# First tile's graph layer computed between the counted tiles of the prepare stage, second tile's products placed behind the first scores of the memory stage

**Profile.** How to read it: one execution, slowest core, us unless ns; L and a number is a source line. 1 busy time by engine, 2 the same in 40 slices (tenths; PEclk the granted TensorE clock), 3 DMA queues, 4 the chain that set the end, 5 groups by cost and what they waited for, 6 DMA issues and landing times. The chain is left out here.

```text
span 2271.8 us, 31704 instructions
## 1 busy us (share of the span) xinstructions
PE 1956.3 (86%) x10158; PEld 1136.7 (50%) x10163; DVE 1392.1 (61%) x3965; ACT 800.4 (35%) x1923; POOL 773.3 (34%) x849
## 2 busy tenths in 40 slices
PE   7997887988987987977688979699999884999997
PEld 4343443343433443332145434488888644777675
DVE  5883498898898898898661253478787633111111
ACT  0011244444444444333222220377777420222221
POOL 0000377777777777777400000111111000221221
PEclk9998999998998999999898989899999995999999
DMA  4001399999999999999810370733522142333451
GB/s 154 12 29 72 140 393 405 396 398 404 398 403 398 396 402 400 391 396 395 323 56 1 118 245 0 222 108 114 146 94 85 36 190 84 107 110 111 113 183 28
DMA packets 142942, 480.32 MB, mean 211 GB/s; under 512 B 16606, under 2 KB 17278, under 8 KB 142560
## 3 DMA queue, kind: packets, MB, share of 16 engines
q0 software_dynamic: 99952, 353.16, 41.2%
q1 hardware_dynamic: 42864, 125.60, 16.8%
HBM read 446.58 MB, written 32.11 MB: 211 GB/s over the span
## 5 line engine op out<-in xcount | busy, mean ns | idle before, releaser
L489 POOL DMA_INDIRECT m_ring<-in_table,m_rows_at x640 | 652.1, 1019 | 257.5 <-issue 142.0
L854 PE MATMUL m_acc<-m_ring,m_diag 64*64 64x512 f32 x2560 | 423.9, 665 | 129.9 <-ACT m_diag L663 129.8
L549 DVE CUSTOM_DVE_ANT_0 m_ring<-m_ring,m_coming,m_part 128x512 f32<-128x512 f32 x640 | 442.6, 748 | 42.8 <-DMA m_ring<-in_table,m_rows_at 33.1
L854 PEld LDWEIGHTS m_acc<-m_ring,m_diag 64*64 64x64 f32 x2560 | 132.8, 144 | 385.9 <-ACT m_diag L663 293.2
L663 ACT ACTIVATE m_diag<-m_eye,m_inner 128x64 f32<-128x64 f32 x640 | 222.0, 347 | 278.6 <-DVE m_inner L549 278.3
L1931 PEld LDWEIGHTS e_psU<-e_rowsT,x_w 128*128 128x128 f32 x1472 | 170.7, 195 | 14.2 <-issue 14.2
L1931 PE MATMUL e_psU<-e_rowsT,x_w 128*128 128x128 f32 x1472 | 171.1, 278 | 2.9 <-DMA x_w<-in_we 1.8
L1423 DVE TENSOR_TENSOR a_pT<-a_psT,a_pT 128x512 fp32r<-128x512 f32 (+1 forms) x240 | 139.9, 598 | 40.2 <-ACT a_pT L1458 37.5
L1940 PE MATMUL e_psY<-x_w,e_hT 128*128 128x512 f32 x368 | 161.7, 592 | 0.0
L1458 ACT ACTIVATE a_pT<-a_psT 128x512 fp32r<-128x512 f32 (+1 forms) x240 | 122.7, 528 | 97.4 <-PE a_psT L1357 97.4
L1332 POOL DMA_DIRECT2D a_q<-qk_parts x80 | 43.1, 540 | 295.5 <-PE a_psS L1346 295.1
(11 more groups left out here) (330 smaller groups left out, 2729.2 us busy)
## 6 DMA issues: line engine op xcount, KB each, us to landing
x_w<-in_we SPq DMA_DIRECT2D x16, 2048.0 KB, 10.7
xnT<-edge_log_counts SPq DMA_DIRECT2D x40, 640.0 KB, 3.9
m_ring<-in_table,m_rows_at POOLq DMA_INDIRECT x640, 6.4
qk_parts<-p_parts SPq DMA_DIRECT2D x32, 320.0 KB, 4.1
a_k<-qk_parts SPq DMA_DIRECT2D x32, 320.0 KB, 9.5
edge_log_counts<-p_log_cnt SPq DMA_DIRECT2D x10, 640.0 KB, 6.2
a_q<-qk_parts POOLq DMA_DIRECT2D x80, 64.0 KB, 2.1
edge_counts<-cnt SPq DMA_DIRECT2D x10, 320.0 KB, 2.2
```

The lines of the kernel that those rows point to most:

```text
L489: pool.indirect_dma_start(ring[:, slot, :], None, ins["table"], bass.IndirectOffsetOnAxis(rows_at[:, h, k:k + 1], 0)).then_inc(s_land[slot ...
L549: dve.tensor_tensor_reduce(ring[:, slot, 0:D], ring[:, slot, 0:D], coming[:, t % 2, :], part[:, b, k:k + 1], 0.0, ALU.mult, ALU.add, inner ...
L854: mm = pe.matmul(acc[to, i, :], diag[rows, h % 2 * TOPK + k, :], ring[rows, nth % RING, D:2 * D], start=h == 0 and k < 2, stop=h == HEADS ...
```

**Timings so far.**

| | us |
|---|---|
| median of 3 runs | 2265.46 (2265.28 to 2266.74) |
| the profiled execution, its own time | 2273.55 |
| its span | 2271.8 |
| prepare stage, up to its barrier | 0 to about 199.9 |
| memory stage, before its first gather | 199.9 to 260.50 |
| PE busy over the span | 1956.3 (86%) |
| DVE busy | 1392.1 (61%) |
| ACT busy | 800.4 (35%) |

**Reference program.**

```python
xn = _layernorm(x, axis=-1)                                  # x: 1250 nodes x 512
# graph layer: mean over the sources of a node's edges (20000 edges, sorted by dst)
neigh_mean = segment_sum(xn[edge_src], edge_dst) / maximum(deg, 1.0)[:, None]
h = xn @ W_self.T + neigh_mean @ W_neigh.T + bias
gnn = layernorm(h) * gamma + beta
# mix: first_term + second_term
mix = mean(xn @ W_v.T, axis=nodes) + xn @ (theta_X.T @ XW_v) / (n * sqrt(d))
x = x + gnn + mix
# memory: 8 heads, each picks 8 of 65536 rows of a table by two top-8 searches in 256 keys
q = layernorm(x) @ Wq + bq
s1, s2 = q1 @ keys[:, 0].T, q2 @ keys[:, 1].T
w_d, w_u = w_down[indices], w_up[indices]
x = x + sum_k relu(x_norm . w_d) * softmax(scores) * w_u
```

**Patch.** In the prepare stage PE, ACT and DVE also compute tile 0's graph layer without its bias, into `h_sum`: the own rows are turned behind tile 0's count, the counts behind tiles 1 and 2, the ten neighbour products run behind tile 3, the turning of their result behind tile 4, and the eight products with `ws` and `wn` behind tile 6. All of this shares the two banks of `psT` with the products, numbered 0 to 15 in the order of PE (`bank(n)`). The mean now shares a gap with product 4, and products 6 and 7 share the last. The counts of tiles 0 and 1 are kept as floats in `cnt_f`, so the memory stage loads counts from tile 2 on. The ones matrix for the mean becomes a single column with the rows as weights: four products of one column for a tile in place of one of 512. The clearing zeros are gone; the first turn of each counting loop is written out and its first chunk starts the sum. DVE's loop over the tiles is written out, and the mean is added behind tile 6's one-hots, not ahead of them.

In the memory stage PE begins with `mixed(0)` alone, DVE with the layer sum from `h_sum`. Tile 1's neighbour products, its turned rows and its three groups of products stand behind `scores(0)`, and its layer sum on DVE behind `tops(2)` in the loop.

The diff, cut to its core:

```diff
+MEAN = 10
...
-        xmean, xbar, ones = sb("xmean", [P, D]), sb("xbar", [P, KC, P]), sb("ones", [P, P])
+        xmean, xbar, ones = sb("xmean", [P, KC]), sb("xbar", [P, KC, P]), sb("ones", [P, P])
...
-            dve.tensor_scalar(many_u[:, :], bounds_f[:, 3, :], 1.0, 1.0, ALU.max, ALU.add)
+            dve.tensor_scalar(many_u[:, :], bounds_f[:, 3, :], 3.0, 1.0, ALU.max, ALU.add)
...
+            def first_degrees():
+                dve.wait_ge(s["cnt_out"], 1)
+                dve.tensor_scalar(rdeg[:, :], deg[:, 0:1], 1.0, None, ALU.max)
+                dve.drain()
+                dve.reciprocal(rdeg[:, :], rdeg[:, :]).then_inc(s["rdeg"], 1)
+
+            def add_mean():
+                dve.wait_ge(s["w"], 48)
+                dve.wait_ge(s["made"], MEAN + 1)
+                dve.tensor_tensor(beta[:, :], beta[:, :], psT[:, MEAN % 2, :], ALU.add).then_inc(s["added"], 1)
+                dve.drain()
+                dve.tensor_tensor(c.x[:, :, :], c.x[:, :, :], beta[:, :].unsqueeze(1).to_broadcast([P, NT, D]), ALU.add)
+
+            for t in range(NT):
+                one_hots(t, t % 2)
+                if t == 2:
+                    first_degrees()
+                elif t == 6:
+                    add_mean()
...
-            act.activation(xmean[:, :], psT[:, 1, :], ACT.Copy, scale=1.0 / N).then_inc(s["xmean"], 1)
+            act.activation(xmean[:, :], psT[:, 1, 0:KC], ACT.Copy, scale=1.0 / N).then_inc(s["xmean"], 1)
             for i, n in enumerate((3, 1, 2)):
                 act.wait_ge(s["flip"], max(2, i + 1))
                 act.activation(gram[:, n, 0:n * P], FLIP[n], ACT.Copy).then_inc(s["flipped"], 1)
+            act.wait_ge(s["xmean"], 1)
+            for k in range(KC):
...
             counts(0)
-            act.wait_ge(s["made"], 1)
-            act.activation(xbar[:, :, :], psT[:, 0, :].rearrange("p (k n) -> p k n", k=KC), ACT.Copy).then_inc(s["kept"], 1)
-            product(0)
-            for t in range(1, KC):
-                counts(t)
-                product(t)
-            counts(KC)
-            for t in range(KC + 1, NT - 1):
-                counts(t)
-                product(t - 1)
-            counts(NT - 1)
+            act.activation(cnt_f[:, :], C2[0][:, 0:NP], ACT.Copy).then_inc(s["cnt_f"], 1)
+            keep_product(0, 0)
+            keep_turned(1, own)
+            counts(1)
+            keep_piece(2, 0)
+            keep_piece(3, 1)
+            keep_product(4, 1)
+            counts(2)
+            keep_piece(5, 2)
+            act.wait_ge(s["cnt_out"], 2)
+            act.activation(cnt_f[:, :], cnt16[:, 1, :], ACT.Copy).then_inc(s["cnt_f"], 1)
+            keep_product(6, 2)
+            act.wait_ge(s["cnt_f"], 2)
+            counts(3)
+            keep_near(7)
+            counts(4)
+            keep_product(8, 3)
+            keep_turned(9, nearT)
+            counts(5)
+            keep_product(11, 4)
+            counts(6)
...
-                mm = pe.matmul(psT[:, 1, :], ones[:, :], x, start=t == 0, stop=t == NT - 1)
+                for m in range(KC):
+                    mm = pe.matmul(psT[:, 1, m:m + 1], x[:, m * P:(m + 1) * P], ones[:, 0:1], start=t == 0 and m == 0, stop=t == NT - 1,
+                                   skip_group_check=True)
...
-                for a, n in CHUNKS:
-                    pe.matmul(C2[b][:, a:a + n], zero[:, 0:P], zero[:, 0:n], start=True, stop=True, skip_group_check=True)
-                with pe.Fori(0, many) as i:
+                for j in range(4):
+                    pe.wait_ge(s[f"hot{b}"], before * 4 + (j + 1))
+                    for a, n in CHUNKS:
+                        mm = pe.matmul(C2[b][:, a:a + n], hot_dst[:, b, j, :], hot_src[:, b, j, a:a + n], start=j == 0,
+                                       stop=True, skip_group_check=True)
+                    mm.then_inc(s[f"hot_free{b}"], 1)
...
+            def bank(n):
+
+                if n < 2:
+                    pe.wait_ge(s["flipped"], 3)
+                elif n - 2 < MEAN:
+                    pe.wait_ge(s["kept"], n - 1)
+                elif n - 2 == MEAN:
+                    pe.wait_ge(s["added"], 1)
+                else:
+                    pe.wait_ge(s["kept"], n - 2)
+                return psT[:, n % 2, :]
...
+            def mean(n):
+                to = bank(n)
+                pe.wait_ge(s["xbar"], KC)
+                for k in range(KC):
+                    mm = pe.matmul(to, xbar[:, k, :], wv[:, k, :], start=k == 0, stop=k == KC - 1)
+                mm.then_inc(s["made"], 1)
+
...
+            def neighbours(n):
+                to = bank(n)
+                for a in range(NT):
+                    mm = pe.matmul(to, sent[:, a, :], c.xn_rows(a), start=a == 0, stop=a == NT - 1)
+                mm.then_inc(s["made"], 1)
+
+            def first_layer(n):
+                to = bank(n)
+                pe.wait_ge(s["ahead"], 96)
+                pe.wait_ge(s["kept"], 10)
+                for k in range(KC):
+                    pe.matmul(to, own[:, k, :], ws[:, k, :], start=k == 0, stop=False)
+                for k in range(KC):
+                    mm = pe.matmul(to, nearT[:, k, :], wn[:, k, :], start=False, stop=k == KC - 1)
+                mm.then_inc(s["made"], 1)
...
             count(0)
-            pe.wait_ge(s["flipped"], 3)
-            for k in range(KC):
-                mm = pe.transpose(psT[:, 0, k * P:(k + 1) * P], xmean[:, k * P:(k + 1) * P], c.ident[:, :])
-            mm.then_inc(s["made"], 1)
-            pe.wait_ge(s["w"], 48)
-            product(0)
-            for t in range(1, KC):
-                count(t)
-                product(t)
-            count(KC)
-            pe.wait_ge(s["kept"], KC)
-            for k in range(KC):
-                mm = pe.matmul(psT[:, 1, :], xbar[:, k, :], wv[:, k, :], start=k == 0, stop=k == KC - 1)
-            mm.then_inc(s["mean"], 1)
-            for t in range(KC + 1, NT - 1):
-                count(t)
-                product(t - 1)
-            count(NT - 1)
+            product(0, 0)
+            turn(1, c.xn_rows(0))
+            count(1)
+            piece(2, 0)
+            piece(3, 1)
+            product(4, 1)
+            count(2)
+            piece(5, 2)
+            product(6, 2)
+            count(3)
+            neighbours(7)
+            count(4)
+            product(8, 3)
+            turn(9, near)
+            count(5)
+            mean(10)
+            product(11, 4)
+            count(6)
+            first_layer(12)
+            count(7)
+            product(13, 5)
+            count(8)
+            product(14, 6)
+            product(15, 7)
+            count(9)
...
-        cnt, cnt_f, sent = sb("cnt", [P, NP], U16), sb("cnt_f", [P, NP]), sb("sent", [P, NT, P])
-        near, nearT, own = sb("near", [P, D]), sb("nearT", [P, KC, P]), sb("own", [P, KC, P])
-        rdeg, h_sum = sb("rdeg", [P, NT]), sb("h_sum", [P, D])
+        cnt, sent = sb("cnt", [P, NP], U16), sb("sent", [P, NT, P])
+        near, nearT, rdeg = sb("near", [P, D]), sb("nearT", [P, KC, P]), sb("rdeg", [P, NT])
...
+            sp.dma_start(cnt[:, :], c.counts[2]).then_inc(s["cnt_in"], 16)
...
+            for t in range(3, NT):
+                sp.wait_ge(s["cnt_f"], t - 2)
...
-            dve.wait_ge(s["layer"], u + 1)
-            dve.tensor_tensor(h_sum[:, :], psH[:, 1, :], bias[:, :], ALU.add).then_inc(s["h_sum"], 1)
+            if u:
+                dve.wait_ge(s["layer"], u + 1)
+            dve.tensor_tensor(h_sum[:, :], psH[:, 1, :] if u else h_sum[:, :], bias[:, :], ALU.add).then_inc(s["h_sum"], 1)
...
+            dve.wait_ge(s["layer"], u + 1)
...
-            dve.drain()
-            dve.reciprocal(rdeg[:, :], rdeg[:, :]).then_inc(s["rdeg"], 1)
...
+            dve.tensor_scalar(rdeg[:, :], deg[:, :], 1.0, None, ALU.max)
+            dve.drain()
+            dve.reciprocal(rdeg[:, :], rdeg[:, :]).then_inc(s["rdeg"], 1)
+            dve.tensor_tensor(eye2[:, :], c.ident[:, 0:HALF], c.ident[:, HALF:P], ALU.add).then_inc(s["eye2"], 1)
...
-            layer_sum(dve, 1)
...
+                if q == 0:
+                    layer_sum(dve, 1)
...
-            own_rows(0)
-            counts(0)
-            for g in range(3):
...
-            act.wait_ge(s["eye2"], 1)
             layer_root(0)
             piece(1, 0)
             piece(1, 1)
             x1_root(0)
             piece(1, 2)
-            near_rows(1)
             act.wait_ge(s["w"], 32)
...
             soften(0)
+            act.wait_ge(s["rdeg"], 1)
+            near_rows(1)
             own_rows(1)
-            near_turned(1)
             for b in range(2):
                 queries(2, b)
...
             soften(1)
-            layer_root(1)
-            counts(2)
+            act.wait_ge(s["eye2"], 1)
             for q in range(last_pair + 1):
                 t, j = q // STEPS, q % STEPS
                 diagonals(t, 2 * j)
+                if q == 0:
+                    layer_root(1)
...
```

(16 more changed lines are left out.)

137 lines of the change are left out of this document (75 added, 62 removed).

**Forecast.** The prediction took the gather stream, counted from its first gather, to bound the kernel. First gather 28.8 us earlier, less 0.6 lost in the ring, gives 28.2: 2265.46 - 28.2 = 2237 us, range 2232 to 2247.

**Outcome.** Change in run time: -1.2%.

The changed kernel takes 2239.75 us, the median of 4 runs (2237.65 to 2243.98), beside 2266.1 for the kernel before on the same chip (4 runs, 2265.28 to 2272.4). The ratio is 0.988, with a 95% interval of 0.9857 to 0.9903, so it is 26 us faster. The prediction was 2237, range 2232 to 2247. The profiled execution took 2243.98, its span is 2242.2.

A forecast was written before the change was run, and what follows sets the result against it.

The forecast's parts named there:

- What bounds the kernel: Memory stage: 640 gathers keep DMA busy, some 843 us for all, so the stage ends one fixed stretch behind its first gather.
- The count's part of the prepare stage: Prepare stage, PE: zeros -5.4, mean's turnings -0.4, turnings +2.0, neighbour products +8.6, layer +6.9, copy wait +1.2, DVE wait -2.6 us.
- The two waits: PE while counting: 1.2 us behind tile 1's count for ACT's copies, and 0.5 left of the wait on DVE at tile 7.
- The columns: Prepare stage, mean as one-column products: eight loads 0.73 us a tile instead of 0.86, -1.3 us for ten tiles.
- The start of the memory stage: End of the prepare stage: terms sum to +9.0 us, so the memory stage starts at 209.0 instead of 199.97.
- Up to the first gather: Memory stage start: 5.0 + 0.2 + 3.9 + 11.8 + 1.8 = 22.7 us, between 19.3 and 26.6; first gather at 231.7.
- The ring: Behind the first gather: first sums start 19.1 us after it, 17th gather due at 20.2; loss 0.6 us, between 0 and 4.
- waits in the gaps: Rival, prepare stage: PE waits 0.5 to 1.2 us more in each of nine gaps, total 2242 to 2248; chance 0.12.
- the clock held down by the columns: Rival, Gram phase: small column products let PE's clock fall, nine tiles lose 26 us, total 2263; chance 0.06.
- the starved ring: Rival, memory stage: PE at half clock for tile 1, 17th and 25th gather 4 to 9 us late, 2241 to 2246; chance 0.06.
- the slower case: Rival, memory stage: clock stays at half from the barrier on, the gather stream stands 25 us, total 2277; chance 0.02.

The follow-up runs named there:

- late sums: The changed kernel with twelve idle products of 512 columns added on PE behind tile 1's layer, ahead of the first sums; 2246.53 us (one run).
- the repetition: The changed kernel run once more without any edit; 2243.51 us (one run).
- first half alone: The changed kernel with tile 1's neighbour products again ahead of the first scores and its layer sum ahead of the loop; 2246.21 us, ratio 0.9901.
- the kernel with only the second half: The kernel before with tile 1's neighbour products, turned rows and product groups behind the first scores, tile 0's layer still in the memory stage; 2262.83 us, ratio 0.9964.

**Why the prediction was right, and where it was off.**

- **What bounds the kernel: right.** The gathers take 848.3 us from first to last, before 848.45 (844.6 to 848.7 in all traces but the one with late sums), and the next stage's first product is at 1117.92, 25.0 us earlier, with the first gather 24.5 earlier. The block moved as a whole.
- **The count's part of the prepare stage: right.** Without the Gram phase the terms add up to +10.3 (-5.4 - 0.4 + 2.0 + 8.6 + 6.9 + 1.2 - 2.6). From the first instruction of the count to the memory stage it was 153.1 us (46.89 to 199.97) and is 163.6 now: +10.5. The two waits are 1.03 and 0.50, forecast 1.2 and 0.5. The zeros alone measured 4.6, not 5.4, and this is no contradiction: 0.5 of the difference is the wait at tile 7, which has its own term in the sum and which the zeros fill when they are put back, and 0.2 is the first count, where they are short. In the repetition this part took 165.0, since its first count ran cold.
- **The columns: wrong, -1.3 forecast and +0.3 measured** for ten tiles (3.05 against 3.02); the shorter copy of the mean, which had no term, gives 0.4 back. The price of a column load was near: 0.81/8 = 0.10 us where I took 0.09 from the earlier trace rows. But I set it against 0.86 for the ones product, and the eight Gram products beside it take 2.24 instead of 2.16 now, which no row of before showed. The estimate by the rule that I had weighed against my row, from the Trainium skill ("TensorE: Matmul & The Clock Gate", section "LDWEIGHTS (loading the stationary operand)", 107 ns for 128 columns), comes nearer: 0.85 for eight, and the trace has 0.81.
- **The start of the memory stage: 212.4, not 209.0.** Of the 3.4 of miss, 1.6 are the columns. Another 2.3 are the cold start of the Gram phase, for which the sum has no term: the second tile takes 1.6 more than before (17.64 to 22.28), and the first 0.7 more (11.67 to 17.64), since its columns ran cold too. In the repetition neither was there (its first count was cold instead). The shorter wait ahead of the first count (0.5) and an earlier first Gram product (0.2) go the other way, and 0.2 is the count's part. The stage began at 209.7 to 212.4 in the four traces with just this prepare stage (the changed kernel twice, first half alone, late sums); with idle products in it at 210.3, 211.8, 211.9 and 214.8. The kernel before had 199.97, and its prepare stage 202.25 in the kernel with only the second half. So the true cost is some 10, and the 12.4 of the two profiled runs has chance in it.
- **Up to the first gather: 23.6, forecast 22.7.** The products with `kv` 5.18 (5.0), the turned rows 9.19 behind the stage's start (9.1). Behind that it is 14.4, not 13.6: the half clock in projection and scores costs 2.6 and I had taken 1.8 of the possible 3.8. The mechanism was right, the term too small.
- **The ring: right.** Sums 18.8 behind the first gather (19.1), 17th gather 20.9 behind it without a wait, loss 0 (0.6, from 0 to 4). The run with idle products ahead of the sums shows that it was indeed this close.
- **The total.** 24.7 us are gained in the trace, against 28.2 forecast; 26.35 by the medians. The forecast of 2237 comes within 3 us of 2239.75, and the measurement can't tell much less. That the number is so near is in part luck: the stages behind the gathers, which the forecast left at nothing, differ by 4.9 us between the two profiled runs, more than the 3.5 by which the front part was overestimated. The rivals: waits in the gaps, the clock held down by the columns, the starved ring and the slower case didn't come; the columns don't cost the clock, but they don't gain.

**What to carry to other kernels.**

When a stream of transfers bounds the stage, count the time up to its first transfer, and what frees its first buffers: work ahead of the first is worth moving even into an earlier stage where it costs its full length (12.4 us paid there; this and the work put behind the first transfer took 36.9 off the way to it, some 7 to 8 of them the second). Work put behind it is free until the ring runs out. Dense work that is moved away from a chain of small dependent steps leaves TensorE at half clock there: of the 8.2 us that moving tile 1's work could give, 2.6 were lost that way, and ten idle products brought back 3.7, the cold start of the stage included. Before explaining 5 us, look at the stages that weren't touched.

**What I had not expected of the hardware.**

- The moment at which TensorE's clock rises or falls differs between runs of the same code: the same eight products 4.00 or 2.40 us, the same first count 2.33 or 4.02 us. At these places it moves the start of the memory stage by some 2 us, in a later stage the total by up to 6.
- At the very start the granted clock in the records reads 1.00 while eight products take 4.6 us that take 2.3 to 2.4 later, and 2.32 at once when idle products run ahead of them. There I read the clock from the duration, not from the record.
- A tile's eight Gram instructions take 2.24 us up to the first one-column product behind them, and 2.16 up to the product with ones. Why the one-column products lengthen them isn't shown.
